# Layer-0 attention: the causal masks of a step added ahead of its score products

### Which function is being tuned?

```python
def _L0_attn_ref(x, Wq, Wk, Wv, Wo, ...):
    Q, K, V = (proj(Wq, bq), proj(Wk, bk), proj(Wv, bv))      # 16 heads of 16
    Q = _apply_rope(Q, cos, sin); K = _apply_rope(K, cos, sin)
    scores = jnp.einsum('bhqd,bhkd->bhqk', Q, K) * (1.0 / math.sqrt(D_K))
    scores = jnp.where(causal[None, None], scores, -jnp.inf)
    probs = jax.nn.softmax(scores, axis=-1)
    att = jnp.einsum('bhqk,bhkd->bhqd', probs, V)
    ...
x = x + s * g     # s: attention of layernorm(x), g: silu of a feed-forward block; twice
```

### Which lines change?

`causal` writes the mask of a unit first, into its diagonal blocks, with `start=True`; a unit with two diagonal blocks gets both in one matmul with a strided output and the mask read twice. The products then add onto the bank with `start=False`. In each step the mask of the maxima unit and that of the exp unit come one after the other, and then all products. The waits for a free bank, a free exp region and the placed row maxima now stand in front of the masks.

```diff
--- before.py
+++ after.py
@@ -500,37 +500,64 @@
                         pe.wait_ge({"S": max_done, "m": m_done, "T": att_done}[kind], n + 1)
                     return A[r % NA]
 
-                def pieces(n):
+                def causal(bank, starts, tri):
+
+                    out = bank[:, :].rearrange("p (b x) -> p b x", x=P)
+                    if len(starts) > 1:
+                        out = out[:, starts[0] // P::(starts[1] - starts[0]) // P, :]
+                    else:
+                        out = out[:, starts[0] // P:starts[0] // P + 1, :]
+                    pe.matmul(out, ident_bf[:, :], tri[:, :].unsqueeze(1).broadcast_to([P, len(starts), P]),
+                              start=True, stop=False, skip_group_check=True)
+
+                def pieces_causal(n):
+                    p, u, hh = units[n]
+                    bank, at, starts = bank_free(("S", n)), 0, []
+                    for i, k, w in MAX_UNITS[PHASES[p][1]][u]:
+                        at += w
+                        if (i + 1) * P == k + w:
+                            starts.append(at - P)
+                    if starts:
+                        causal(bank, starts, mask)
+                    return not starts
+
+                def scores_causal(n):
+                    p, u, hh = units[n]
+                    if n == FIRST[p]:
+
+                        pe.wait_ge(m_placed[p % 2], 16 * 2 * HG * (p // 2 + 1))
+                    if n < NR:
+
+                        pe.wait_ge(v_out, n + 1)
+                    else:
+
+                        pe.wait_ge(exp_done, n - NR + 1)
+                    at, starts = 0, []
+                    for j, q, w in EXP_UNITS[PHASES[p][1]][u]:
+                        if q == j * P:
+                            starts.append(at)
+                        at += w
+                    if starts:
+                        causal(R[n % NR], starts, mask_t)
+                    return not starts
+
+                def pieces(n, start):
                     p, u, hh = units[n]
                     h = HG * PHASES[p][0] + hh
-                    bank, at = bank_free(("S", n)), 0
-                    for i, k, w in MAX_UNITS[PHASES[p][1]][u]:
-                        diag = (i + 1) * P == k + w
+                    bank, at, unit = A[ring_index["S", n] % NA], 0, MAX_UNITS[PHASES[p][1]][u]
+                    for m, (i, k, w) in enumerate(unit):
                         last = pe.matmul(bank[:, at:at + w], qz[:, h, i * P:i * P + P], kz[:, h // 2, k:k + w],
-                                         start=True, stop=not diag)
-                        if diag:
-                            last = pe.matmul(bank[:, at + w - P:at + w], ident_bf[:, :], mask[:, :], start=False, stop=True)
+                                         start=start and m == 0, stop=m == len(unit) - 1, skip_group_check=True)
                         at += w
                     last.then_inc(pieces_ready, 1)
 
-                def scores(n):
+                def scores(n, start):
                     p, u, hh = units[n]
                     h = HG * PHASES[p][0] + hh
-                    if n == FIRST[p]:
-
-                        pe.wait_ge(m_placed[p % 2], 16 * 2 * HG * (p // 2 + 1))
-                    if n < NR:
-
-                        pe.wait_ge(v_out, n + 1)
-                    else:
-
-                        pe.wait_ge(exp_done, n - NR + 1)
-                    at = 0
-                    for j, q, w in EXP_UNITS[PHASES[p][1]][u]:
+                    at, unit = 0, EXP_UNITS[PHASES[p][1]][u]
+                    for m, (j, q, w) in enumerate(unit):
                         last = pe.matmul(R[n % NR][:, at:at + w], kz[:, h // 2, j * P:j * P + P], qz[:, h, q:q + w],
-                                         start=True, stop=q != j * P)
-                        if q == j * P:
-                            last = pe.matmul(R[n % NR][:, at:at + P], ident_bf[:, :], mask_t[:, :], start=False, stop=True)
+                                         start=start and m == 0, stop=m == len(unit) - 1, skip_group_check=True)
                         at += w
                     last.then_inc(scores_ready, 1)
 
@@ -568,10 +595,15 @@
                     last.then_inc(t_ready, 1)
 
                 for step in range(STEPS):
-                    if step < ALL:
-                        pieces(step)
-                    if 0 <= step - LAG < ALL:
-                        scores(step - LAG)
+                    maxima, exps = step < ALL, 0 <= step - LAG < ALL
+                    if maxima:
+                        first_piece = pieces_causal(step)
+                    if exps:
+                        first_score = scores_causal(step - LAG)
+                    if maxima:
+                        pieces(step, first_piece)
+                    if exps:
+                        scores(step - LAG, first_score)
                     for p in range(NP):
                         if M_STEP[p] == step:
                             maxima_transposed(p)
```

More of the change, by code:

```diff
@@ L501, in bank_free @@
                     return A[r % NA]
-                def pieces(n):
+                def causal(bank, starts, tri):
[7 more added lines that the diff above has]
+                def pieces_causal(n):
                     p, u, hh = units[n]
-                    h = HG * PHASES[p][0] + hh
-                    bank, at = bank_free(("S", n)), 0
+                    bank, at, starts = bank_free(("S", n)), 0, []
                     for i, k, w in MAX_UNITS[PHASES[p][1]][u]:
-                        diag = (i + 1) * P == k + w
-                        last = pe.matmul(bank[:, at:at + w], qz[:, h, i * P:i * P + P], kz[:, h // 2, k:k + w],
-                                         start=True, stop=not diag)
-                        if diag:
-                            last = pe.matmul(bank[:, at + w - P:at + w], ident_bf[:, :], mask[:, :], start=False, stop=True)
-                        at += w
-                    last.then_inc(pieces_ready, 1)
-                def scores(n):
+                        at += w
+                        if (i + 1) * P == k + w:
[4 more added lines that the diff above has]
+                def scores_causal(n):
                     p, u, hh = units[n]
-                    h = HG * PHASES[p][0] + hh
                     if n == FIRST[p]:
@@ L527, in scores @@
                         pe.wait_ge(exp_done, n - NR + 1)
-                    at = 0
+                    at, starts = 0, []
                     for j, q, w in EXP_UNITS[PHASES[p][1]][u]:
+                        if q == j * P:
[6 more added lines that the diff above has]
+                    p, u, hh = units[n]
+                    h = HG * PHASES[p][0] + hh
+                    bank, at, unit = A[ring_index["S", n] % NA], 0, MAX_UNITS[PHASES[p][1]][u]
+                    for m, (i, k, w) in enumerate(unit):
+                        last = pe.matmul(bank[:, at:at + w], qz[:, h, i * P:i * P + P], kz[:, h // 2, k:k + w],
+                                         start=start and m == 0, stop=m == len(unit) - 1, skip_group_check=True)
+                        at += w
+                    last.then_inc(pieces_ready, 1)
+                def scores(n, start):
+                    p, u, hh = units[n]
+                    h = HG * PHASES[p][0] + hh
+                    at, unit = 0, EXP_UNITS[PHASES[p][1]][u]
+                    for m, (j, q, w) in enumerate(unit):
                         last = pe.matmul(R[n % NR][:, at:at + w], kz[:, h // 2, j * P:j * P + P], qz[:, h, q:q + w],
-                                         start=True, stop=q != j * P)
-                        if q == j * P:
-                            last = pe.matmul(R[n % NR][:, at:at + P], ident_bf[:, :], mask_t[:, :], start=False, stop=True)
+                                         start=start and m == 0, stop=m == len(unit) - 1, skip_group_check=True)
                         at += w
```

### What did one profiled run look like?

One profiled execution on the slowest core, in us unless ns is written; L12 is line 12 of the kernel. 1 busy time (PEld: TensorE's weight loads), 2 busy tenths in 40 slices (PEclk: granted clock), 3 DMA queues, 4 the chain that ended last, 5 costly groups with the idle time before them and its releaser, 6 DMA issues. The chain is left out here.

```text
span 442.7 us, 7517 instructions; the slowest of 8 cores (437.0 to 442.7 us)
## 1 busy us (share of the span) xinstructions
PE 384.2 (87%) x2190; PEld 265.0 (60%) x2190; DVE 270.7 (61%) x534; ACT 203.7 (46%) x380; POOL 73.4 (17%) x76
## 2 busy tenths in 40 slices
PE   0577898998999999899896879998878799799997
PEld 0366694665565465445354868887667566466664
DVE  4898939866765857566100695455899724275640
ACT  5356762055654655465874334335423422444330
POOL 8476730000000000000000080020423204000000
PEclk9998998589999999899999779999989899999999
DMA  7500000000000000000001999200000000400000
GB/s 173 135 0 2 1 1 2 1 2 2 3 1 1 4 2 2 1 1 1 4 1 29 321 347 334 90 2 0 0 2 0 0 3 0 155 36 0 2 0 13
DMA packets 5558, 18.58 MB, mean 42 GB/s; under 512 B 1296, under 2 KB 2704, under 8 KB 4752
## 3 DMA queue, kind: packets, MB, share of 16 engines
q1 hardware_dynamic: 5520, 18.11, 13.2%
HBM read 17.84 MB, written 0.13 MB: 41 GB/s over the span
## 5 line engine op out<-in xcount | busy, mean ns | idle before, releaser
L627 DVE TENSOR_REDUCE a_part<-a_A 128x4 f32<-128x512 f32 (+1 forms) x160 | 97.2, 633 | 41.5 <-PE a_A L512 29.7
L598 ACT ACTIVATE a_prob<-v_raw 128x512 f32<-128x512 f32 (+1 forms) x160 | 83.3, 558 | 74.4 <-PE v_raw L533 50.1
L509 PE MATMUL a_A<-kz,qz 128*128 128x512 f32 (+2 forms) x192 | 78.6, 447 | 1.7 <-DVE a_part L627 1.1
L530 PE MATMUL v_raw<-qz,kz 128*128 128x512 f32 (+2 forms) x192 | 70.2, 403 | 4.2 <-DMA qz<-a_m_rows 4.2
L509 PEld LDWEIGHTS a_A<-kz,qz 128*128 128x128 f32 x192 | 40.7, 214 | 27.6 <-issue 26.4
L530 PEld LDWEIGHTS v_raw<-qz,kz 128*128 128x128 f32 x192 | 38.0, 200 | 12.1 <-issue 11.1
L550 PE MATMUL a_O<-a_prob,vz 128*32 128x512 f32 (+3 forms) x384 | 39.7, 500 | 1.4 <-ACT a_prob L598 1.4
L1599 POOL TENSOR_TENSOR wkv_hi<-x_tok,zero 128x1024 fp32r<-128x1024 f32 x2 | 4.2, 2118 | 189.5 <-DMA x_tok<-in_wkv 189.5
L512 PE MATMUL a_A<-mask,ident_bf 128*128 128x128 bf16 x128 | 30.9, 242 | 0.0
L533 PE MATMUL v_raw<-mask_t,ident_bf 128*128 128x128 bf16 x128 | 28.3, 232 | 0.0
L1464 DVE TENSOR_REDUCE a_neg_max<-a_S 128x1 f32<-128x256 f32 (+3 forms) x16 | 13.2, 823 | 20.3 <-PE a_S L1368 20.3
(11 more groups left out here) (208 smaller groups left out, 792.0 us busy)
## 6 DMA issues: line engine op xcount, KB each, us to landing
wf<-in_wf SPq DMA_DIRECT2D x6, 384.0 KB, 6.4
wq<-in_wq SPq DMA_DIRECT2D x1, 2048.0 KB, 28.5
a_wo<-in_wo SPq DMA_DIRECT2D x1, 2048.0 KB, 9.8
wd<-in_wd SPq DMA_DIRECT2D x1, 1792.0 KB, 25.3
wg<-in_wg SPq DMA_DIRECT2D x1, 1760.0 KB, 16.0
wu<-in_wu SPq DMA_DIRECT2D x1, 1760.0 KB, 20.1
first<-in_x_tok SPq DMA_DIRECT2D x4, 256.0 KB, 5.1
qz<-a_m_rows SPq DMA_DIRECT2D x64, 2.0 KB
```

The lines of the kernel that those rows point to most:

```text
L509: last = pe.matmul(bank[:, at:at + w], qz[:, h, i * P:i * P + P], kz[:, h // 2, k:k + w], start=True, stop=not diag)
L530: last = pe.matmul(R[n % NR][:, at:at + w], kz[:, h // 2, j * P:j * P + P], qz[:, h, q:q + w], start=True, stop=q != j * P)
L598: act.activation(prob[:, n // HG % RING, hh, 0:w], R[n % NR][:, 0:w], ACT.Exp).then_inc(exp_done, 1)
L627: dve.tensor_reduce(part[:, c, g % 2, hh, slot:slot + w // P], A[ring_index["S", step] % NA][:, 0:w].rearrange("p (b x) -> p b x", x=P), AX.X,
```

### What were the times without the change?

| what | value |
|---|---|
| median of 3 runs | 445.35 us |
| profiled execution: its own time, span of its slowest core | 444.27 us, 442.7 us |
| spans of cores 0 to 3, cores 4 to 7 | 439.1 to 442.7 us, 437.0 to 437.8 us |
| granted clock, median of each die | 0.950, 0.965 |
| TensorE busy over the span | 384.2 us (87%), 2190 matmuls |
| VectorE, ScalarE busy | 270.7 us (61%), 203.7 us (46%) |
| maxima products L509 | x192, 78.6 us, mean 447 ns |
| their masks L512 | x128, 30.9 us, mean 242 ns |
| exp products L530 | x192, 70.2 us, mean 403 ns |
| their masks L533 | x128, 28.3 us, mean 232 ns |
| row maxima on VectorE, L627 | x160, mean 633 ns |
| exponential on ScalarE, L598 | x160, mean 558 ns |

### What did the forecast say?

The prediction took TensorE to bound layer 0's attention once both score streams run. Its terms, 9.9 - 1.3 - 0.6 - 2.4 - 0.6, sum to 5.0 us saved; it forecast 440.4 us, range 435.8 to 443.8.

### What happened to the run time?

New time over old: 0.9845, so faster.

The time falls from 444.69 us to 437.66 us, medians of 8 runs each: ratio 0.9845, 95% interval 0.9822 to 0.9869, so 7.0 us faster. The forecast was 440.4 us, range 435.8 to 443.8.

The account below looks back on a forecast made before the run.

Parts of the forecast that it names:

- Main cause: Layer 0's attention: each mask-to-product switch on TensorE exposes about 0.07 us beyond the mask's columns; fewer switches save 9.9 us.
- The gross saving: Layer 0's attention: switches fall from 256 to about 115, 141 x 0.07 = 9.9 us, less 1.3 and 0.6.
- 32 narrow products: In 32 maxima units a 128-wide product, now followed directly by a product, hardly hides its weights: 1.3 us lost.
- The DMA's share: TensorE's 4 waits for row maxima: 2.4 us of savings become wait, 0.6 us for waiting ahead of the maxima products.
- Maxima alone, ahead of the first exp product: Early stretch with maxima alone: held by VectorE, so 0.6 us is taken off the saving.
- The way to the other side: Both buffer waits ahead of either product starve VectorE and ScalarE: 10 us lost against 8 gained, 447 us; slower 0.05.

### Why was the prediction right, and where its terms were off?

**Main cause: right in direction, wrong in what the cost hangs on.** The forecast charged each switch from a bf16 mask to the fp32 product behind it with 0.07 us beyond the mask's columns, so that fewer switches make the kernel faster. It is faster, by 7.0 us (444.69 to 437.66 us), and by 8.1 us in layer 0's attention (174.2 to 166.1); a step with two diagonal blocks on both sides went from 0.98 to 0.76 us. But the cost isn't one for each switch. The main cause of the gain is that fewer fp32 products stand right behind a matmul of only 128 columns, where each waits 0.07 us (an exposed place), or behind value products, where it waits 0.10. With the masks of a step side by side but one matmul for each diagonal block, there are as many switches as with the change, and the attention took 170.0 us, 3.9 more. With the single masks made 256 wide, 128 more columns in each of 91 matmuls at as many switches, the kernel took 437.62 us, the stretch with both streams 114.4 against 114.3, and a step with two of them 0.64 us against 0.65. That the product waits for its fp32 weights is the reading that fits: a 128-wide fp32 product exposes the fp32 product behind it as a mask does, a bf16 mask behind value products costs 0.01 us where an fp32 product costs 0.10, and the load records have 190 ns for fp32 weights and 96 for bf16. No run changed the load by itself.

**The gross saving: 9.9 us forecast, less 1.3 and 0.6; 9.8 us measured.** Outside the stretch of maxima alone, the one with both streams lost 8.8 us of TensorE's work (120.0 to 114.3 us although the DMA wait grew by 3.1) and the exp products alone 1.0 us. The step that was off is the count of one place of 0.07 us for each step with a mask: 256 before, 115 after. The unit lists give 135 steps with a mask, 21 of them with maxima alone; with 135 the term is 121 x 0.07 = 8.5 us and the whole forecast gain 3.6 us in place of 5.0. That it came near the 7.0 measured is in part luck, as two effects that it left out made the saving larger: a mask of 256 columns exposes nothing, and a mask behind value products costs 0.01 us where an fp32 product costs 0.10. On the other side 32 narrow products followed directly by another cost 0.07 us each, 2.2 us, not 1.3.

**The DMA's share: 2.4 us and 0.6 us forecast, 3.1 us measured.** TensorE's four waits for the row maxima grew from 4.2 to 7.3 us. From the first of a phase's eight DMAs to TensorE's going on it is 6.2 us before and 6.2 to 6.3 after, and whatever the steps meanwhile save becomes wait. How much of it is due to the wait standing ahead of the maxima products was not separated.

**Maxima alone, ahead of the first exp product: no gain forecast, 1.4 us measured (23.5 to 22.1).** The prediction took VectorE for the limit of that stretch. It is at full clock. But a part of the stretch runs at half clock, and there TensorE is the limit: a step with two diagonal blocks took 0.91 us (82.42 to 83.33) and takes 0.78 (82.32 to 83.10). Full clock also came back earlier. The busy times of core 4 in stretches of 4 us (TensorE, its weight loads, VectorE, ScalarE, GpSimd, then the granted clock, DMA share and GB/s), before and after:

```profile
84.00:88.00 4.00, 3.96 (x17) 2.82 (x16) 3.02 (x8) 0.00 (x0) 0.00 (x0) 0.50 0.00 0
88.00:92.00 4.00, 4.00 (x19) 2.27 (x18) 3.17 (x6) 1.98 (x4) 0.00 (x0) 0.77 0.00 0
```

```profile
84.00:88.00 4.00, 3.58 (x22) 2.20 (x21) 3.90 (x9) 0.26 (x1) 0.00 (x0) 0.98 0.00 0
88.00:92.00 4.00, 4.00 (x30) 2.71 (x32) 3.89 (x10) 3.71 (x7) 0.00 (x0) 1.00 0.00 0
```

The gain comes with the merging: at a distance of 37 steps every kernel that has it takes 22.1 to 22.4 us here, those with one matmul for each diagonal block 23.5. Why the clock rises sooner isn't shown.

**The way to the other side did not come.** It was that both buffer waits ahead of every product starve VectorE and ScalarE. On the slowest core VectorE's waits for the maxima products fell from 39.8 us to 34.5, ScalarE's for the exp products from 71.9 to 65.0.

**What each part of the change is worth.** Here merging means one matmul for the two diagonal blocks of a unit, and pairing that the masks of a step's two units stand side by side. Masks ahead of their products, nothing else: 441.54 us (ratio 0.9908). With the pairing added: 440.41 us (0.9877). With the merging added instead: 437.24 us (0.9802), no slower than the whole change (437.66 us, 0.9845; intervals overlap). So beside the merging the pairing brings nothing as the kernel stands. It does save TensorE 3.0 us there, but 1.3 us of this turns into more wait for the DMA, and by estimate 1.7 us into a stretch of 3.4 us at half clock. With the change this stretch follows the longest wait on seven cores and the one before it on the eighth; with the merging alone it is there on 2 of 8. With the exp products 41 steps behind in place of 37 the waits are gone, and the pairing shows: 428.57 us with it, 432.03 without.

**Not settled.** The attention is 8.1 us shorter, the kernel 7.0. What follows the attention takes 202.0 to 203.2 us on all cores after, and took 198.0 to 198.4 on four cores before and 198.9 to 203.1 on the others. Stretches at half clock lie differently in it; what places them wasn't tried. Nor was the load of the weights changed by itself.

### What carries over to other kernels?

A small matmul between fp32 ones costs more than its columns: look at the distance from its start to the next product's, and at how long the matmul ahead of each fp32 weight load is. Put narrow bf16 matmuls side by side or merge them until they cover the next load. And when an engine gets faster between a DMA's issue and its wait, move that wait further away in the same change: here the exp products 41 steps behind the maxima in place of 37 gave 9 us on top of the 7 (437.66 to 428.57 us, 7.6 us of it in the attention).

### What did the hardware show that was not expected?

- Columns can be free. 128 more columns in each of 91 mask matmuls left the stretch with both streams at 114.4 us against 114.3 and the kernel at 437.62 us against 437.66 (ratios 0.9805 and 0.9845, with intervals that overlap), as they fill the time in which the fp32 product behind them waited.
- A gap of about 2 us on TensorE can be followed by half clock, and its length alone doesn't decide. Behind the longest wait, of 1.8 us, the clock fell to 1.2 GHz on 8 of 8 cores in the kernel before, on 2 of 8 with merging alone, on 1 of 8 with the masks only put ahead. Where it was 2.3 to 2.4 us, the clock fell on 8 of 8 with the pairing alone and on 7 of 8 with the change; the eighth had fallen behind its wait before, of 1.7 us. With the pairing alone it fell on two cores behind waits of 1.6 us too, and behind the three waits of 0.8 us in the kernel before never. Each time the drop lasted about 3.4 us, an estimated cost of 1.7 us.
